# q and k products of an attention kernel as three products of rounded parts, with the parts of the image made on GpSimd

## The edit

For images 2 to 15 each q or k product becomes three products of fp32r operands: high by high, high by low, low by high. The weights are split once, on GpSimd. For each such image GpSimd rounds `hid` to `hid_high` directly after making it, and subtracts to get `hid_low` after the maxima's parts of the next unit, ahead of the multiplication by the inverse denominators. To find the memory, several small buffers share places, and the loads and waits at the end of attention are moved to fit. The first two images keep the plain products.

```diff
+        hid_high, hid_low = sb("hid_high", [128, PIXELS], fp32r), sb("hid_low", [128, PIXELS], fp32r)
...
-        inv = sb("inv", [128, PIXELS // CH])
+        inv = den
...
+        wqk_high, wqk_low = sb("wqk_high", [128, 2 * C], fp32r), sb("wqk_low", [128, 2 * C], fp32r)
...
-        wconv = sb("wconv", [128, C])
-        wconv_high, wconv_low = sb("wconv_high", [128, C], fp32r), sb("wconv_low", [128, C], fp32r)
+        wconv = q_full[:, HIDDEN:HIDDEN + C]
+        wconv_high, wconv_low = wqk_high[:, 0:C], wqk_low[:, 0:C]
...
                 if half == 0 and b == IMAGES - 1:
+                    sp.wait_ge(split_done, 2 * IMAGES)
                     sp.dma_start(wconv[:, :], d["wconv"]).then_inc(ffn_weights_in, 16)
-                    sp.wait_ge(split_done, 2 * IMAGES)
...
+            def round_hidden(c):
+                pool.wait_ge(hid_ready, c + 1)
+                at_least(pool, qk_ready, c * 4)
+                nc.gpsimd.tensor_copy(hid_high[:, :], hid[:, :]).then_inc(hid_rounded, 1)
+
+            def rest_of_hidden(c):
+                pool.wait_ge(hid_rounded, c + 1 - PROLOGUE)
+                nc.gpsimd.tensor_tensor(out=hid_low[:, :], in0=hid[:, :], in1=hid_high[:, :].bitcast(fp32),
+                                        op=ALU.subtract).then_inc(hid_split, 1)
+
+            def split_qk_weights():
+                nc.gpsimd.tensor_copy(wqk_high[:, :], first_weights[:, 0:2 * C]).then_inc(wqk_rounded, 1)
+                pool.wait_ge(wqk_rounded, 1)
+                nc.gpsimd.tensor_tensor(out=wqk_low[:, :], in0=first_weights[:, 0:2 * C],
+                                        in1=wqk_high[:, :].bitcast(fp32), op=ALU.subtract).then_inc(wqk_split, 1)
...
                 if half == 0 and has_image(b + 2):
                     group_statistics(b)
                     scale_and_shift(b)
+                    if b + 2 >= PROLOGUE:
+                        round_hidden(b + 2)
                 if half == 0 and b == IMAGES - 1:
                     inverse_rms(0)
                 if has_unit(u + 1):
                     maximum_parts(u + 1, 0)
+                if half == 0 and PROLOGUE <= b + 2 < IMAGES:
+                    rest_of_hidden(b + 2)
                 if half == 1 and has_image(b + 2):
                     split(q_full, q_high, q_low, b + 2, 0)
+                if half == 1 and b == -1:
+                    split_qk_weights()
                 if half == 0 and has_image(b - 1) and part is None:
                     normalise(b - 1)
                     add_projection(b - 1, 0)
...
                 if c >= PROLOGUE:
                     wait_for_place(job_place[(c - 1, *LAST_K) if n == 3 else (c - 2, 1, QK_STEPS[n])])
+                    part, half = slice(C * (n // 2), C * (n // 2) + C), slice(HALF * t, HALF * t + HALF)
+                    product(qk_bank(c, n), (wqk_high[:, part], wqk_low[:, part]),
+                            hid_high[:, half], hid_low[:, half]).then_inc(qk_ready, 1)
+                    return
...
                     if n == 0:
-                        pe.wait_ge(hid_ready, b + 3)
+                        pe.wait_ge(hid_split, c + 1 - PROLOGUE)
+                        if c == PROLOGUE:
+                            pe.wait_ge(wqk_split, 1)
                     qk_product(c, n)
...
                     dve.wait_ge(stack_in, UNITS * (16 * STACK_DMAS))
+                    dve.wait_ge(qk_ready, 4 * IMAGES)
```

More of the change, by code:

```diff
@@ L166, in build @@
         rows = sb("rows", [128, 32], fp32r)
-        stats = sb("stats", [128, 2, 6])
-        mean_var = sb("mean_var", [128, 2])
+        neg_halves = sb("statistics", [128, 16])
+        stats, mean_var = neg_halves[:, 0:12].rearrange("p (a b) -> p a b", a=2), neg_halves[:, 12:14]
         gn = sb("gn", [128, 12])
@@ L198, in build @@
         averager = sb("averager", [128, 32])
-        rms_in, rms_out, mean_eps, eps, neg_halves = (sb(name, [128, 16]) for name in (
-            "rms_in", "rms_out", "mean_eps", "eps", "neg_halves"))
+        rms_in, eps = sb("rms_in", [128, 16]), sb("eps", [128, 16])
+        rms_out = mean_eps = rms_in
         psum = ctx.enter_context(nc.psum_tensor("psum", [128, 8, HALF], fp32))
@@ L241, in build @@
             sem("hid_ready"), sem("qk_ready"), sem("qk_full"), sem("qk_high"), sem("split_done"))
+        hid_rounded, hid_split, wqk_rounded, wqk_split = (
+            sem("hid_rounded"), sem("hid_split"), sem("wqk_rounded"), sem("wqk_split"))
         v_ready, v_full = sem("v_ready"), sem("v_full")
@@ L562, in inverse_rms @@
                 pool.wait_ge(mean_ready, chain + 1)
+                pool.wait_ge(ffn_setup, 3)
                 nc.gpsimd.tensor_tensor(out=rms_out[:, :], in0=mean_eps[:, :], in1=neg_halves[:, :],
@@ L570, in slot @@
                 if half == 0 and b == IMAGES - 1:
+                    pool.wait_ge(gn_mean, IMAGES)
+                    nc.gpsimd.memset(neg_halves[:, :], -0.5).then_inc(ffn_setup, 1)
                     pool.wait_ge(split_done, 2 * IMAGES)
@@ L615, in _ @@
             pool.wait_ge(setup_done, 3)
-            nc.gpsimd.memset(neg_halves[:, :], -0.5).then_inc(ffn_setup, 1)
             nc.gpsimd.memset(eps[:, :], RMS_EPS).then_inc(ffn_setup, 1)
```

## What the kernel has to compute

```python
hid = group_norm(x, norm_w, norm_b)              # 32 groups, x: 16 x 128 x 1024
qkv = einsum('oc,bcl->bol', qkv_w, hid) + qkv_b  # 8 heads of 16 channels
weight = softmax(einsum('bhct,bhcs->bhts', q * scale, k * scale))
h = einsum('bhts,bhcs->bhct', weight, v)
x = x + einsum('oc,bcl->bol', proj_w, h) + proj_b
x = x + conv1x1(gelu(rmsnorm(x, norm1_w)), conv_w, conv_b)
x = x + conv1x1(gelu(conv1x1(rmsnorm(x, norm2_w), ffn_w1, ffn_b1)), ffn_w2, ffn_b2)
```

## The kernel as it stood

| | |
|---|---|
| time, median of 3 | 1645.16 us |
| profiled execution: time, span | 1644.33 us, 1642.2 us |
| TensorE (PE) busy | 1597.0 us, 97% |
| VectorE (DVE) busy | 1437.9 us, 88% |
| ScalarE (ACT) busy | 1341.2 us, 82% |
| GpSimd (POOL) busy | 333.4 us, 20% |
| row maxima on VectorE, L1131, 2048 of them | 1257.4 us busy |
| q and k products, L639, 128 instructions | 74.6 us busy |

### Profiler output for the unedited kernel

One profiled execution on the slowest core, in us unless ns is written; L12 is line 12 of the kernel. 1 busy time (PEld: TensorE's weight loads), 2 busy tenths in 40 slices (PEclk: granted clock), 3 DMA queues, 4 the chain that ended last, 5 costly groups with the idle time before them and its releaser, 6 DMA issues.

```text
span 1642.2 us, 29687 instructions
## 1 busy us (share of the span) xinstructions
PE 1597.0 (97%) x10602; PEld 673.1 (41%) x10602; DVE 1437.9 (88%) x2414; ACT 1341.2 (82%) x2479; POOL 333.4 (20%) x411
## 2 busy tenths in 40 slices
PE   4999999999999999999999999999999998899999
PEld 2433333333333333333343434343434333455555
DVE  4999999999999999999999999999999993455552
ACT  1389898989898989888888888888898887576664
POOL 3101121111111111121111111111111131321220
PEclk8799999999999999999999999999999998999999
DMA  6133333333333333333333333333333320233331
GB/s 120 30 48 60 61 60 61 60 61 60 61 60 61 60 61 60 61 60 60 60 61 60 61 60 61 47 60 48 60 48 60 49 63 29 88 112 117 104 99 69
DMA packets 58610, 105.91 MB, mean 64 GB/s; under 512 B 32864, under 2 KB 33632, under 8 KB 58464
## 3 DMA queue, kind: packets, MB, share of 16 engines
q1 hardware_dynamic: 55968, 95.11, 33.6%
q10 hardware_dynamic: 2496, 8.91, 1.5%
HBM read 34.48 MB, written 9.05 MB: 27 GB/s over the span
## 4 chain that ended last, share of the span: by engine, by line
PE 91%; DVE 4%; SPq 2%; DMA 1%; issue 1%; ACT 0%; POOL 0%; ACTq 0%; DVEq 0%; POOLq 0%
PE psum L749 30%; PE psum L733 20%; PE psum L715 17%; PE psum L862 7%; PE psum L639 4%; DVE maxes L1131 3%; PE psum L833 2%; PE psum L834 2%; PE psum L835 2%; PE psum L631 2%; PE psum L676 2%; SPq L371 2%; PE psum L870 1%; DMA q_stack<-rows 1%; DMA k_stack<-k_low 1%
## 5 line engine op out<-in xcount | busy, mean ns | idle before, releaser
L1131 DVE TENSOR_REDUCE maxes<-psum 128x1 f32<-128x512 f32 x2048 | 1257.4, 684 | 44.7 <-PE psum L715 38.9
L1019 ACT ACTIVATE probs<-psum 128x512 f32<-128x512 f32 x2048 | 1076.3, 598 | 156.7 <-PE psum L733 143.3
L715 PE MATMUL psum<-k_stack,q_stack 62*128 62x512 f32 x2048 | 700.1, 441 | 7.4 <-DMA k_stack<-k_low 5.2
L733 PE MATMUL psum<-q_stack,k_stack 64*128 64x512 f32 x2048 | 686.8, 437 | 3.1 <-DMA q_stack<-rows 1.6
L749 PE MATMUL psum<-probs,values 128*32 128x512 f32 (+1 forms) x5120 | 573.2, 520 | 0.0
L733 PEld LDWEIGHTS psum<-q_stack,k_stack 64*128 64x128 f32 x2048 | 330.7, 186 | 312.5 <-ACT probs L1019 270.7
L715 PEld LDWEIGHTS psum<-k_stack,q_stack 62*128 62x128 f32 x2048 | 337.1, 187 | 262.8 <-DVE maxes L1131 231.9
L749 PEld LDWEIGHTS psum<-probs,values 128*32 128x32 f32 x5120 | 100.9, 108 | 194.7 <-issue 190.4
L493 POOL CAST parts<-neg_max 128x16 fp32r<-128x16 f32 x64 | 12.5, 196 | 549.1 <-DVE neg_max L1110 549.1
L862 PE MATMUL psum<-probs,first_weights 128*128 128x512 f32 x256 | 116.6, 598 | 0.9 <-DVE raw L1299 0.9
L1029 ACT ACTIVATE probs<-psum,params_sb 128x512 f32<-128x512 f32 x128 | 82.0, 686 | 20.9 <-PE psum L835 14.8
(11 more groups left out here) (95 smaller groups left out, 926.4 us busy)
## 6 DMA issues: line engine op xcount, KB each, us to landing
q_stack<-q_high SPq DMA_DIRECT2D x128, 128.0 KB, 3.8
k_stack<-k_high SPq DMA_DIRECT2D x128, 128.0 KB, 5.2
values<-inv_rms_rows SPq DMA_DIRECT2D x32, 512.0 KB, 5.0
x_sb<-in_x SPq DMA_DIRECT2D x16, 512.0 KB, 7.4
q_stack<-rows SPq DMA_DIRECT2D x512, 2.0 KB
attn<-raw SPq DMA_DIRECT2D x128, 64.0 KB, 2.3
inv_den<-inv_den_rows SPq DMA_DIRECT2D x128, 64.0 KB, 2.3
out<-raw ACTq DMA_DIRECT2D x16, 512.0 KB, 6.7
```

Of the source, the lines that this page charges most:

```text
L715: nc.tensor.matmul(bank_of(max_place[tile]), q_stack[used, place, p, chunk % 4, chunk // 4, :], k_stack[used, place, p, HALF * key_half:HA ...
L733: nc.tensor.matmul(psum[:, tile % BANKS, :], k_stack[used, place, p, 128 * chunk:128 * chunk + 128], q_stack[used, place, p, :, t, :], sta ...
L1019: nc.scalar.activation(probs[:, tile % PROBS, :], psum[:, tile % BANKS, :], ACT.Exp, scale=SCALE).then_inc(probs_ready, 1)
L1131: nc.vector.tensor_reduce(maxes[:, chunk // 4, j, 4 * p + chunk % 4, key_half:key_half + 1], bank_of(max_place[max_tile(u, s, k)]), axis=A ...
```

## On the chip

Change in run time: +2.7%.

The changed kernel takes 1688.74 us (median of four runs, 1683.98 to 1692.02), the kernel before 1644.86 us: 43.9 us slower, a ratio of 1.0266 (95% interval 1.0251 to 1.0281). The forecast was 1665 us.

The account below looks back on a forecast made before the run. VectorE's row maxima were taken to bound attention of images 2 to 15. A 31 us delay from GpSimd's subtraction less 9 us from shorter products made 22 us slower, less if PSUM banks hide some: 1665 us, range 1650 to 1675.

Parts of the forecast that it names:

- VectorE's row maxima bound attention, and idle time added to VectorE is added to the kernel: Attention of images 2 to 15: VectorE's row maxima set the time, busy 79.94 of 82 us.
- The multiplication had no slack, so the subtraction ahead of it delays TensorE in full: 13 x 2.38 = 31 us: GpSimd, 13 images: the 2.38 us subtraction directly ahead of the multiplication makes TensorE and VectorE idle as long, 31 us.
- A wait of TensorE costs its own length and nothing more: TensorE at the projection, 13 images: unspoken in the sum, which counted 2.38 us a wait and no clock term.
- A product of three parts saves 0.41 us, and VectorE takes back up to 9 us of that: 56 q and k products: 1.10 us becomes 0.69 us, 23 us of TensorE; VectorE regains at most 9 us.
- The idle time behind a q or k product goes away when the product gets shorter: VectorE after q and k products, 14 images: takes back at most the idle time they cause, 0.64 us an image.
- The strongest way to the other side: Multiplication has slack or filled banks cover 2.38 us, shorter products free VectorE: kernel takes 1635 us; chance of faster 0.13.

## Looking back

### Why the prediction had the direction and the place right and the size wrong

Forecast were 1665 us and a range of 1650 to 1675 us, from 31 us for a delay less 9 us for shorter products; measured were 1688.74 us, 43.9 us more than before. The main cause is a delay on GpSimd: a subtraction of 2.38 us stands directly ahead of the multiplication that the projection waits for, in 13 images. With that one operation moved behind the multiplication, and all other work of the change kept, the kernel took 1644.19 us against 1644.84 us before. Of the 43.9 us, 27 us are the wait itself and 17 us the half clock of TensorE that follows it; the products of rounded parts, which were the other term, gave back 1 to 2 us at most, too little for the measured times to show.

- **VectorE's row maxima bound attention, and idle time added to VectorE is added to the kernel.** Right. Its idle time ahead of the maxima went from 44.7 to 85.3 us and the profiled span grew by 39.7 us. In three kernels the extra idle time of 13 images gave the extra time of the kernel: in the changed one 42 us less 1 to 2 us, against 39.7 us of span; with TensorE's wait filled with other products 27 us, against 26.7 us; with only half of the subtraction ahead of the multiplication 12.9 us, against 12.8 us.

- **The multiplication had no slack, so the subtraction ahead of it delays TensorE in full: 13 x 2.38 = 31 us.** Right in its mechanism, a little too large. With the plain products put back and only GpSimd's parts kept, the kernel took 1689.74 us, so the delay needs nothing else of the change. The step that was a little off is the length. From the small operation of GpSimd ahead of both (the maxima's parts) to the projection's start it was 842.19 - 839.40 = 2.79 us before and is 871.40 - 866.48 = 4.92 us after, 2.13 us more and not 2.38, mostly because the projection started 0.23 us after the multiplication's end before and 0.05 us after it now. VectorE idles 2.05 to 2.10 us more in an image at full clock. With half of the subtraction ahead of the multiplication the kernel was 12.8 us slower, half of the 26.7 us that the whole costs at full clock.

- **A wait of TensorE costs its own length and nothing more.** This step failed. It stands unspoken in the sum, which had no term for the clock, and it is the larger miss: 17 us. After the change TensorE stands still for 2.2 us while the multiplication ends, and behind nine of the 13 waits of the profiled execution the granted clock falls to half (1.2 GHz). The projection's product behind the wait then takes up to 2.08 us and not 1.10 us, the scores behind it are slow too, and VectorE idles 3.8 to 3.9 us in most of these images and not 2.35 us. When the same wait was filled with eight products whose result is thrown away, the clock stayed at full (2.4 GHz) in all 13 images and the kernel took 1671.51 us, 17.2 us less than the changed one. Waits of 1.1 us, with half of the subtraction moved behind the multiplication, left the clock at full in all 13 images. The Trainium skill, in "TensorE: Matmul & The Clock Gate", section "HAM oscillation — how this bites in real kernels", describes this pattern: TensorE idles between groups of products, its clock is throttled again, and the next group starts cold. The trace here agrees, with a clock of 1.00 from 864 to 868 us, a wait that begins at 869.17 us, and a clock of 0.64 from 872 to 876 us. In the example of the Trainium skill the waits are for transfers and last about 3 to 5 us; here 2.2 us were enough in nine of 13 cases.

- **A product of three parts saves 0.41 us, and VectorE takes back up to 9 us of that.** This step failed as well. The forecast set the busy time of a plain product, 1.10 us, which holds the overlapped end of a pipelined product, against the distance between two triples in an unbroken row of triples, 0.69 us. Both have to be distances, and at the place where the product stands. There, from the start of the first q product to the next score, it was 1.03 us and is 0.87 us: 0.16 us saved, 9 us of TensorE for 56 products and not 23. Of the 0.25 us by which the forecast was too high, 0.07 us came from the busy time of the plain product and 0.18 us from the triple, which takes that much longer between the score products than in the feed-forward stage, where triple follows triple. The Trainium skill says in "TensorEngine Tiling (Array Packing)", section "Key Properties", that changing the tiling mode drains TensorE. That fits, since the scores use half of the array's rows each and the q and k products all of them: from the last score to the first part it is 0.47 us (892.93 to 893.40), from the last part to the next score 0.32 us (893.95 to 894.27), and from the second part to the third 0.23 us. But no run here takes it alone.

- **The idle time behind a q or k product goes away when the product gets shorter.** It hardly moved: from 0.36 to 0.31 us behind the last k product and from 0.28 to 0.22 us behind the first q product, where the forecast let both go to nothing. Over all images VectorE's idle time fell by 1.7 us in the kernel with the subtraction moved, and the kernel's time by 0.65 us, which is inside its interval (ratio 0.9988 to 1.0007). The 9 us that TensorE saved hardly reached VectorE, which was busy nearly all the time already; why 0.16 us less of TensorE took only 0.05 to 0.07 us off VectorE's idle time, no run shows.

- **The strongest way to the other side**, a faster kernel because the multiplication has slack or filled PSUM banks cover the delay: no. Of the 2.38 us at full clock, VectorE idled 2.05 to 2.10 us more, so only 0.3 us was covered.

Put together with what the runs measured, 27 + 17 - 1 = 43 us, against 43.9 us.

What stays open: the waits are alike within 0.02 us, and the clock fell behind nine of them and not behind the other four. With the plain products put back it fell behind the first, the second and then every other wait. So regular an order speaks for the moment at which a wait begins, and against chance; but no run moved that moment, so this is not shown. How often it falls may also be what makes this kernel's times scatter (1683.98 to 1692.02 us) more than those of the kernel with the waits filled (1670.15 to 1673.01 us): the four launches of 1683.98, 1687.89, 1689.58 and 1692.02 us had a mean granted clock of 0.975, 0.975, 0.973 and 0.970.

### What to carry to other kernels

An operation on an engine that is busy a fifth of the time can cost nothing, or nearly its full length times the number of rounds, by its place in that engine's list: look at what the next operation starts after, and who waits for its end, before putting one ahead of it. When TensorE is made to stand still, price the wait and then what the clock does behind it; in the profile the second shows as an ordinary product that takes up to twice its time. And price a replaced product by the distance between starts at its own place, not by a busy time against a distance from an unbroken run of its kind.

### What was not expected of the hardware

- A wait of 2.2 us, in an engine otherwise busy nearly without a break, was enough for the granted clock to fall to half behind it in nine of 13 cases (eight of 13 in the kernel with plain products); waits of 1.1 us were not, in 13 of 13. In one image the slow stretch came late: the projection's product still took 1.13 us and a second idle time of VectorE, 1.73 us, followed it.
- Eight useless products of 2.11 us in the wait made the kernel 17.2 us faster than leaving TensorE idle.
- GpSimd made 3.4 us of new work in each image (1.04 us for the rounding, 2.38 us for the subtraction) beside VectorE's maxima without slowing them: they take 1257.4 us in all before and 1256.1 us with this work in place.
